# Three of eight experts in three fp16 passes, their weights split on chip

## What was changed

Experts 5, 6 and 7 (`SPLIT` and up) get fp16 products. ScalarE writes the fp16 value of each weight times 64, VectorE or GpSimd the fp16 rest, in three pieces of 128x1024 for each expert. The high halves of expert 5 are made behind ScalarE's last head copy of the attention, those of expert 6 in ScalarE's steps of experts 0 to 2 (scaled in place first, as GpSimd subtracts), those of expert 7 in its steps of experts 3 to 5. The low halves of experts 5 and 7 are VectorE's, those of 6 GpSimd's. The layer's input and the hidden values are split into two fp16 halves too. A product is then high x high, low x high and high x low, into a down accumulator of its own for these experts. Semaphores and the new names for them (one hunk) are left out of the diff.

```diff
@@ -52,6 +52,7 @@
     FH = F // C
     ST = 2
     LATE = 4
+    SPLIT = 5
 
     with ExitStack() as ctx:
         def sb(name, shape, dt=F32):
@@ -181,19 +182,21 @@
         xT32 = over(C * N)
         qT = over(KN).rearrange("p (t n) -> p t n", t=KC)
         v32 = over(H * DH // 2)
+        lg = over(KN).rearrange("p (t n) -> p t n", t=KC)
+        lookup = base
         gate = over(KN).rearrange("p (t n) -> p t n", t=KC)
         pos = over(KN).rearrange("p (t n) -> p t n", t=KC)
         N1 = N + 1
         KN1 = KC * N1
         fl = over(KN1).rearrange("p (t n) -> p t n", t=KC)
         fr = over(KN).rearrange("p (t n) -> p t n", t=KC)
-        lg = over(KN).rearrange("p (t n) -> p t n", t=KC)
         shift16 = over(KN1 // 2, I16).rearrange("p (t n) -> p t n", t=KC)
         even = over(KN1 // 2, I16).rearrange("p (t n) -> p t n", t=KC)
         mask = over(len(BITS) * KN1 // 2, I16).rearrange("p (b t n) -> p b t n", b=len(BITS), t=KC)
         tab = over(2 * KN1).rearrange("p (a t n) -> p a t n", a=2, t=KC)
         drop = over(KN1).rearrange("p (t n) -> p t n", t=KC)
         toward = over(2 * KN).rearrange("p (k t n) -> p k t n", k=2, t=KC)
+        lookup_end = base
         aT = over(KN).rearrange("p (u n) -> p u n", u=KC // 2)
         oT = over(KN).rearrange("p (r u n) -> p r u n", r=2, u=KC // 2)
         hmax = over(KC)
@@ -210,6 +213,21 @@
         hid = over(2 * FH).rearrange("p (k n) -> p k n", k=2)
         hidT = over(2 * C * P).rearrange("p (k c n) -> p k c n", k=2, c=C)
 
+
+        x3T16 = sb("x3T16", [P, 2, C * N], F16)
+        hidT16 = sb("hidT16", [P, 2, 2, C, P], F16)
+        half_words = GU + DN
+        assert lookup + 2 * half_words <= lookup_end
+        split_of = [arena2[:, lookup:lookup + half_words], arena2[:, lookup + half_words:lookup + 2 * half_words],
+                    flat_of[SPLIT - LATE][:, 0:half_words]]
+        gu16 = [t[:, 0:GU].bitcast(F16).rearrange("p (a c h n) -> p a c h n", a=2, c=C, h=C) for t in split_of]
+        dn16 = [t[:, GU:GU + DN].bitcast(F16).rearrange("p (a k c n) -> p a k c n", a=2, k=F // P, c=C) for t in split_of]
+
+        def pieces(e, a):
+            k = e - SPLIT
+            flat32 = flat_of[e - LATE]
+            return ([(flat32[:, c * GU // C:(c + 1) * GU // C], gu16[k][:, a, c].rearrange("p h n -> p (h n)")) for c in range(C)]
+                    + [(flat32[:, GU:GU + DN], dn16[k][:, a].rearrange("p k c n -> p (k c n)"))])
 
         in_x, in_const, in_wqk, in_cols, in_iw, in_wv, in_wih, in_whh = (
             sem(n) for n in ("in_x", "in_const", "in_wqk", "in_cols", "in_iw", "in_wv", "in_wih", "in_whh"))
@@ -274,6 +294,7 @@
         UP = [bank[:, k, :] for k in range(UPS)]
         HT = [bank[:, 3 + k, 0:C * P] for k in range(2)]
         OUT = bank[:, 5, 0:P]
+        OUT16 = bank[:, 7, 0:P]
 
         SPREAD_AT = 4
         halves = ((0, TA), (TA, MT))
@@ -389,6 +410,16 @@
 
             ln_scale(2)
 
+            def low_half(e, which, ready):
+
+                w32, lo = pieces(e, 1)[which]
+                hi = pieces(e, 0)[which][1]
+                pool.wait_ge(w_hi, ready)
+                pool.tensor_tensor(lo, w32, hi, ALU.subtract).then_inc(w_lo_pool, 1)
+
+            for i in range(3):
+                low_half(SPLIT + 1, i, 3 + i + 1)
+
 
         @block.scalar
         def _(act):
@@ -558,23 +589,51 @@
             take_heads(0)
             take_heads(1)
 
+            def high_half(e, which):
+
+                w32, hi = pieces(e, 0)[which]
+                act.wait_ge(in_ex[e], 32)
+                if e == SPLIT + 1:
+                    act.activation(w32, w32, ACT.Copy, scale=WS).then_inc(w_scaled, 1)
+                    act.wait_ge(w_scaled, which + 1)
+                    act.activation(hi, w32, ACT.Copy).then_inc(w_hi, 1)
+                else:
+                    if e == SPLIT + 2:
+                        act.wait_ge(w_lo, 3)
+                    act.activation(hi, w32, ACT.Copy, scale=WS).then_inc(w_hi, 1)
+
+            act.wait_ge(cope_added, 2)
+            for i in range(3):
+                high_half(SPLIT, i)
+
 
             act.wait_ge(ln_turned, 3)
             act.activation(x3T, T, ACT.Copy).then_inc(x3T_done, 1)
+            act.wait_ge(x3T_done, 1)
+            act.activation(x3T16[:, 0], x3T, ACT.Copy).then_inc(x3_hi, 1)
+
             def take_hidden(e):
                 act.wait_ge(hT_full, e + 1)
-                act.activation(hidT[:, e % 2].rearrange("p c n -> p (c n)"), HT[e % 2], ACT.Copy).then_inc(hT_done, 1)
+                if e < SPLIT:
+                    act.activation(hidT[:, e % 2].rearrange("p c n -> p (c n)"), HT[e % 2], ACT.Copy).then_inc(hT_done, 1)
+                else:
+                    act.activation(hidT16[:, e % 2, 0].rearrange("p c n -> p (c n)"), HT[e % 2], ACT.Copy).then_inc(hT_done, 1)
 
             for e in range(E):
                 act.wait_ge(up_full, e + 1)
                 if e > 1:
                     act.wait_ge(sg_done, e - 1)
-                act.activation(th[:, e % 2], UP[e % UPS][:, 0:FH], ACT.Tanh, scale=0.5).then_inc(th_done, 1)
+                act.activation(th[:, e % 2], UP[e % UPS][:, 0:FH], ACT.Tanh,
+                               scale=0.5 if e < SPLIT else 0.5 / WS).then_inc(th_done, 1)
                 if e == 0:
                     act.wait_ge(e2_in, 1)
                     act.activation(top[:, 3:4], top[:, 2:3], ACT.Exp).then_inc(e2_out, 1)
+                if e < 3:
+                    high_half(SPLIT + 1, e)
                 if e > 1:
                     take_hidden(e - 2)
+                if 2 < e < 6:
+                    high_half(SPLIT + 2, e - 3)
             take_hidden(E - 2)
             take_hidden(E - 1)
 
@@ -904,11 +963,27 @@
                 pe.wait_ge(in_ex[e], 32)
                 if e >= UPS:
                     pe.wait_ge(hid_done, e - UPS + 1)
-                for c in range(C):
-                    for h in range(C):
-                        last = pe.matmul(UP[e % UPS][h * N:(h + 1) * N], x3T[:, c * N:(c + 1) * N],
-                                         gu_of(e)[:, c, h].rearrange("p g n -> p (g n)"), start=(c == 0),
-                                         stop=(c == C - 1))
+                if e < SPLIT:
+                    for c in range(C):
+                        for h in range(C):
+                            last = pe.matmul(UP[e % UPS][h * N:(h + 1) * N], x3T[:, c * N:(c + 1) * N],
+                                             gu_of(e)[:, c, h].rearrange("p g n -> p (g n)"), start=(c == 0),
+                                             stop=(c == C - 1))
+                else:
+                    k = e - SPLIT
+                    pe.wait_ge(x3_lo, 1)
+                    pe.wait_ge(w_hi, 3 * k + 2)
+                    if k == 0:
+                        pe.wait_ge(w_lo, 2)
+                    elif k == 1:
+                        pe.wait_ge(w_lo_pool, 2)
+                    else:
+                        pe.wait_ge(w_lo, 5)
+                    todo = [(c, a, b) for a, b in PASSES for c in range(C)]
+                    for i, (c, a, b) in enumerate(todo):
+                        for h in range(C):
+                            last = pe.matmul(UP[e % UPS][h * N:(h + 1) * N], x3T16[:, b, c * N:(c + 1) * N],
+                                             gu16[k][:, a, c, h], start=(i == 0), stop=(i == len(todo) - 1))
                 last.then_inc(up_full, 1)
 
             def turn_hidden(e):
@@ -920,11 +995,27 @@
             def down(e):
 
                 pe.wait_ge(hT_done, e + 1)
-                for f in range(F // P):
-                    h, j = divmod(f, C)
-                    for c in range(C):
-                        last = pe.matmul(OUT[c * N:(c + 1) * N], hidT[:, e % 2, j, h * N:(h + 1) * N], dn_of(e)[:, f, c],
-                                         start=(e == 0 and f == 0), stop=(e == E - 1 and f == F // P - 1))
+                if e < SPLIT:
+                    for f in range(F // P):
+                        h, j = divmod(f, C)
+                        for c in range(C):
+                            last = pe.matmul(OUT[c * N:(c + 1) * N], hidT[:, e % 2, j, h * N:(h + 1) * N], dn_of(e)[:, f, c],
+                                             start=(e == 0 and f == 0), stop=(e == SPLIT - 1 and f == F // P - 1))
+                else:
+                    k = e - SPLIT
+                    pe.wait_ge(w_hi, 3 * k + 3)
+                    if k == 1:
+                        pe.wait_ge(w_lo_pool, 3)
+                    else:
+                        pe.wait_ge(w_lo, (3, 0, 6)[k])
+                    pe.wait_ge(hT_lo, k + 1)
+                    todo = [(f, a, b) for a, b in PASSES for f in range(F // P)]
+                    for i, (f, a, b) in enumerate(todo):
+                        h, j = divmod(f, C)
+                        for c in range(C):
+                            last = pe.matmul(OUT16[c * N:(c + 1) * N], hidT16[:, e % 2, b, j, h * N:(h + 1) * N],
```

(32 more changed lines are left out.)

## What the kernel has to compute

```python
def _L0_ffn_ref(x, gate_w, gate_up_w, down_w):          # S = 64 rows a core, D = 256, E = 8, F = 512
    router_probs = jax.nn.softmax(x_flat @ gate_w, axis=-1)
    top_k_probs, top_k_idx = jax.lax.top_k(router_probs, 2)
    top_k_probs = top_k_probs / jnp.sum(top_k_probs, axis=-1, keepdims=True)
    gate_up = jnp.einsum('nd,edh->enh', x_flat, gate_up_w)
    hidden = jax.nn.silu(gate_up[..., :F]) * gate_up[..., F:]
    expert_out = jnp.einsum('enf,efd->end', hidden, down_w)
    sel = jnp.take_along_axis(jnp.transpose(expert_out, (1, 0, 2)), top_k_idx[:, :, None], axis=1)
    return jnp.sum(sel * top_k_probs[:, :, None], axis=1)
...
x = x + _L0_xattn_ref(_layernorm(x, axis=-1), ctx_1024, ...)
x = x + _L0_attn_ref(_layernorm(x, axis=-1), ...)
x = x + _L0_ffn_ref(_layernorm(x, axis=-1), L0_ffn_gate_w, L0_ffn_gate_up_w, L0_ffn_down_w)
```

## Baseline

| | before |
|---|---|
| time, median of 3 (lowest to highest) | 130.84 us (130.7 to 131.29) |
| the profiled execution's own time | 131.49 us |
| its span, first to last instruction, slowest core | 129.7 us |
| TensorE products busy | 114.9 us (89%) |
| VectorE busy | 73.1 us (56%) |
| ScalarE busy | 50.2 us (39%) |
| GpSimd busy | 22.9 us (18%) |
| mean granted TensorE clock of the eight cores | 0.973 to 1.000 |

### Its profile

How to read it: one execution, slowest core, us unless ns; L and a number is a source line. 1 busy time by engine, 2 the same in 40 slices (tenths; PEclk the granted TensorE clock), 3 DMA queues, 4 the chain that set the end, 5 groups by cost and what they waited for, 6 DMA issues and landing times.

```text
span 129.7 us, 3213 instructions; the slowest of 8 cores (127.3 to 129.7 us)
## 1 busy us (share of the span) xinstructions
PE 114.9 (89%) x1314; PEld 72.4 (56%) x1314; DVE 73.1 (56%) x243; ACT 50.2 (39%) x153; POOL 22.9 (18%) x32
## 2 busy tenths in 40 slices
PE   5559869979988999889999999958889999999992
PEld 2146647647957866587663495415465332555572
DVE  0135576998756982649727426999743484233310
ACT  3002988079123594345932027072440023222220
POOL 7010345700003209340092100000000100000000
PEclk9965799999999999999999999999999999999999
DMA  4679899997999999600001998999100000000000
GB/s 40 182 149 243 220 342 360 308 328 230 334 335 330 346 307 317 234 32 0 0 5 23 322 241 264 322 302 402 77 0 0 5 0 0 0 0 5 0 0 20
DMA packets 7756, 21.48 MB, mean 166 GB/s; under 512 B 957, under 2 KB 4799, under 8 KB 6335
## 3 DMA queue, kind: packets, MB, share of 16 engines
q1 hardware_dynamic: 7311, 20.63, 50.8%
q10 hardware_dynamic: 432, 0.66, 2.5%
HBM read 21.22 MB, written 0.07 MB: 164 GB/s over the span
## 4 chain that ended last, share of the span: by engine, by line
PE 33%; issue 24%; DVE 19%; ACT 8%; DMA 7%; SPq 6%; POOL 2%; POOLq 0%; DVEq 0%
PE bank L909 11%; DMA arena<-in_ctx_tail 7%; PE bank L926 6%; SPq L296 5%; PE bank L588 4%; ACT e L482 4%; PE bank L595 2%; PE bank L917 2%; DVE e L1032 2%; PE bank L733 2%; DVE e L1042 2%; DVE mx L1037 2%; DVE rr L1023 2%; PE bank L701 1%; DVE e L1063 1%
## 5 line engine op out<-in xcount | busy, mean ns | idle before, releaser
L595 PE MATMUL bank<-idle 128*128 128x512 f16 x121 | 31.5, 394 | 3.4 <-DVE arena L1294 1.7
L595 PEld LDWEIGHTS bank<-idle 128*128 128x128 f16 x121 | 11.4, 104 | 16.3 <-issue 3.3
L733 PE MATMUL bank<-arena,e 128*64 128x129 f32 x156 | 10.6, 278 | 1.4 <-DVE e L1063 0.8
L733 PEld LDWEIGHTS bank<-arena,e 128*64 128x64 f32 x156 | 8.4, 136 | 4.1 <-DVE e L1063 4.1
L354 POOL TENSOR_TENSOR aqk<-aqk 128x1024 f16<-128x1024 f32 x4 | 8.4, 2128 | 11.9 <-DVE e L1063 11.9
L1368 DVE SCALAR_TENSOR_TENSOR arena<-arena,bank 128x256 f32<-128x256 f32 x8 | 3.4, 419 | 10.7 <-ACT arena L572 10.7
L572 ACT ACTIVATE arena<-bank 128x256 f32<-128x256 f32 x8 | 3.1, 383 | 15.4 <-PE bank L909 15.4
L588 PE MATMUL bank<-q,arena 128*128 128x64 f16 x234 | 7.9, 193 | 0.7 <-ACT q L433 0.7
L347 POOL TENSOR_TENSOR ln_r<-ln_var,minus_half 128x1 f32<-128x1 f32 x3 | 1.7, 558 | 36.4 <-DVE ln_var L968 36.4
L588 PEld LDWEIGHTS bank<-q,arena 128*128 128x128 f16 x234 | 7.2, 98 | 1.3 <-ACT q L433 1.0
L909 PE MATMUL bank<-gu_early,arena 128*64 128x512 f32 x32 | 7.3, 597 | 0.0
(11 more groups left out here) (195 smaller groups left out, 225.3 us busy)
## 6 DMA issues: line engine op xcount, KB each, us to landing
gu_early<-in_gu SPq DMA_DIRECT2D x4, 1024.0 KB, 22.9
aqk<-in_aqk SPq DMA_DIRECT2D x1, 2048.0 KB, 15.6
dn_early<-in_dn SPq DMA_DIRECT2D x4, 512.0 KB, 23.7
aqk<-in_gu SPq DMA_DIRECT2D x2, 1024.0 KB, 10.7
arena<-in_gu SPq DMA_DIRECT2D x2, 1024.0 KB, 13.8
arena<-in_ctx_main SPq DMA_DIRECT2D x3, 512.0 KB, 11.6
av<-in_av SPq DMA_DIRECT2D x1, 1024.0 KB, 17.9
wo<-in_wo SPq DMA_DIRECT2D x1, 1024.0 KB, 20.0
```

Of the source, the lines that this page charges most:

```text
L595: pe.matmul(bank[:, b, :], idle16[:, 0:P], idle16[:], start=True, stop=True)
L733: last = pe.matmul(U[c * N:(c + 1) * N], e32[:, t], X[:, t, c], start=(t == 0), stop=(t == MT - 1))
```

## On the chip

The edit cost 1.6% of the run time.

The changed kernel took 133.16 us in the median (132.79 to 133.74), the kernel before 130.82 us. The ratio is 1.0162, with a 95% interval of 1.0121 to 1.0204: slower by 2.3 us. Medians here are over all executions; ratios and the averages of spans are over the fast ones alone, as some executions of any of these kernels fall into a slower state.

What follows compares the result with a forecast made beforehand. TensorE was taken to bound the expert stage; 2.6 us of stall plus 0.2 us at the end less 2.1 us from shorter products gave 0.7 us more, with a tail upward: 131.7 us predicted, range 130.2 to 133.3 us.

Steps and rivals of the forecast that it cites:

- The stall: Before the first down product: six weight passes ahead of ScalarE's first hidden copy start it 2.6 us later.
- 0.3 us for waits on top: ScalarE's queue from its exponential to the first hidden copy: 7.4 us of durations, with waits about 7.7 us.
- The shorter products: TensorE, expert stage: fp16 up products 0.4 us off, down products perhaps 0.3 us off, three times each; together about 2.1 us.
- 0.2 us at the end: Last down product waits for a ScalarE copy and a VectorE subtraction, nearly all hidden: 0.1 to 0.3 us more.
- the tail upward: Beyond the summed 0.7 us: the stall may cost TensorE its clock; no size given.
- The slack that the prediction gave them: Subtractions on VectorE and GpSimd have slack; no size given.
- expert 5's halves would fit ScalarE's idle time before the experts: Before the expert stage: expert 5's fp16 halves fall in ScalarE's idle time; no size given.

## Afterwards

### Why the prediction was right on the side and too low in size

**The stall: right in its place, a third too large (2.6 us for 1.92 us).** The prediction was that ScalarE, with six passes over expert 6's weights in program order ahead of the first hidden copy, would hold back the first down product by 2.6 us. It came 1.92 us later (9.81 us behind the first up product instead of 7.89 us). The whole delay reached the end. This is the main cause of the slower kernel. With the hidden copy moved ahead of the third pair of passes, nothing else changed, the kernel took 129.88 us against 131.23 us of the kernel before beside it (ratio 0.9862), where the change took 133.16 us against 130.82 us (1.0162); the stretch of the experts fell from 25.60 to 23.71 us. With the six passes alone added to the kernel before, it took 132.5 us (1.0095), and its stretch was longer by just the delay of the down product, 1.49 us. The term was mis-sized because durations were added up, with 0.3 us for waits on top that did not come. An instruction of ScalarE shows 0.38 us for a tanh or 1.06 us for a pass, but the next one starts 0.1 us before it ends, unless it needs its result as the second pass of a pair does. A step of tanh and two passes took 2.31 us (the tanhs start at 107.07 and 109.38 us), not 2.48 us, and in the end the copy came at 111.69 us and not at 112.4 us.

The prediction also took 110.17 us, the start of the first down product before, for the moment at which ScalarE's copy is there. The copy was there long before, as ScalarE's timeline of the kernel before shows:

```profile
108.04 0.39 ACT L566 ACTIVATE arena<-bank 128x256 f32<-128x256 f32 x1
```

It ended at 108.43 us; TensorE came to the down product only at 110.17 us, behind an up product and a turn of its own. So ScalarE had 1.7 us to spare there. The forecast delay doesn't depend on this, but the remedy does: with the copy behind two pairs of passes instead of three it still came in time (it ended at 109.61 us on core 3, the product began at 109.77 us).

**The shorter products: right for the up products, too large as a whole.** 2.1 us were forecast, 1.2 us of it from the up products and 0.9 us from the down products, less 0.2 us at the end. The up products of the three experts fell from 1.72 to 1.29 us, 1.29 us in all. The first fp16 down product fell from 1.02 to 0.79 us, 0.23 us. The last two gained nothing: from the start of the first of them, or of the wait that it now fills, to the last addition it was 1.95 us before (125.46 to 127.41 us) and 1.98 us after (125.91 to 127.89 us), for the last one needs a copy by ScalarE and then a subtraction by VectorE, 1.0 us with the gaps. That makes 1.5 us. In the stretch the gain is 1.41 us (25.12 to 23.71 us with the stall gone). So it went from 25.12 to 25.60 us: 1.92 us of stall, less 1.4 us. That is 0.5 us where 0.7 us was forecast, two errors that nearly cancel.

**What the sum lacked: about 1.8 us of the measured 2.3.** The sum of the terms put the time at 131.5 us, the forecast at 131.7 us, and the tail upward was named but not priced; that 133.16 us still lies within the range given is in part luck. One part of the 1.8 us is in that tail. Behind the stall TensorE's granted clock fell to 1.2 GHz on 4 of 16 traced cores, and each lost 1.68 us (stretch 27.28 us); with products on zeros in the gap this happened on none of 16. The time is that of the slowest of eight cores, so what the fall costs depends on which core it hits. In one traced execution it hit a core that ended with a span of 129.3 us while an unhit one took 130.2 us, and cost nothing. In the other it hit the slowest core (130.4 us); less 1.68 us on the hit cores, an unhit one with 129.7 us would have been the slowest, so it cost 0.7 us. Where the change and the kernel before ran side by side the slowest core's span was on average 130.1 us and 129.0 us, 1.1 us apart, 0.5 of it the stretch. But the kernel with the gap filled was not measurably faster than the change beside it (ratios to the kernel before 1.0166 and 1.014, intervals overlapping), and its slowest core's span was 130.8 us on average, no shorter. So the clock's share of the median time stays open.

The other part wasn't forecast at all: the time outside the slowest core's span. It was 1.8 us in the kernel before, hardly varying, 2.5 and 2.8 us on average in the two measurements of the change, 2.0 us with the copy moved, 2.1 and 2.3 us with the gap filled. Eight unused semaphores and two unused tensors added to the kernel before left it at 1.8 us, as did the six ScalarE passes. So it comes with something else that is new in the change, instructions, waits or the rest of the layout; which of them is open, as the traced span can't show it.

**What did not matter.** VectorE's low halves took 2.31 us instead of 1.22 us while GpSimd subtracted, and GpSimd's 3.0 us where the same shape takes 2.13 us alone. With the copy moved these durations were the same (1.22 to 2.32 us), and TensorE's chain ran through without a stop at 23.71 us. The slack that the prediction gave them was there. That expert 5's halves would fit ScalarE's idle time before the experts held too: the first up product started at 102.29 us before and after on core 7, and between 99.9 and 102.3 us before and 99.8 and 102.3 us after over the eight cores.

### What to carry to other kernels

Work that is moved "beside" a bottleneck must be put into the order of the engine that takes it. Look in that engine's queue for the next instruction that the bottleneck waits for, and put the new passes behind it, not ahead: here the order of two calls was worth 1.9 us in the stretch and turned a loss of 1.6% into a gain of 1.4%. Price such a queue by the starts in a timeline rather than by the sum of durations. A stall on TensorE may also cost its clock, on some cores only, so look at every core's stretch and not at the slowest core's alone.

### What the runs showed of the hardware

A wait of 1.85 us, with dense products on both sides of it, was enough to bring TensorE to 1.2 GHz on some cores: 4 of 16, against none of 40 where there was no wait at this place. With a wait of 1.42 us it was none of 8. With such counts the difference between the two lengths may be chance.

VectorE and GpSimd slow each other on two-input operations in SBUF. VectorE's timeline on core 7 of the changed kernel, first ahead of GpSimd's start at 107.25 us and then beside it:

```profile
106.89 1.22 DVE L1478 SCALAR_TENSOR_TENSOR arena<-arena 128x1024 f16<-128x1024 f32 x1
...
108.87 2.31 DVE L1478 SCALAR_TENSOR_TENSOR arena<-arena 128x1024 f16<-128x1024 f32 x1
...
111.94 2.31 DVE L1478 SCALAR_TENSOR_TENSOR arena<-arena 128x1024 f16<-128x1024 f32 x1
```

Its next three, for expert 7 (ns min/median/max, first to last start). The first of them, at 115.44 us, is the one of 1.90 us; the other two start after GpSimd has ended:

```profile
L1478 DVE SCALAR_TENSOR_TENSOR arena<-aqk,arena x3: 1218/1218/1896, 115.4 to 120.1; 128x1024 f16<-128x1024 f32 x3
```

GpSimd's three in a row, first in the timeline and then by duration (ns min/median/max, first to last start):

```profile
107.25 9.01 POOL L418 TENSOR_TENSOR arena<-arena 128x1024 f16<-128x1024 f32 x3 [6.34 <-ACT arena L599]
...
L418 POOL TENSOR_TENSOR arena<-arena x3: 2855/3117/3119, 107.2 to 113.1; 128x1024 f16<-128x1024 f32 x3
```

Looked at one by one, they start at 107.25, 110.06 and 113.14 us and take 2.85, 3.12 and 3.12 us. In the same kernel the same shape on GpSimd took 2.13 us in an earlier stage (line 375). The Trainium skill, "SBUF — State Buffer", "SBUF: two separate sides", says that the two engines share one pair of ports, that one of them holds it for a whole instruction, and that a VectorE operation with two inputs in SBUF needs it against a GpSimd operation that reads there. The trace agrees, and its ends show the turns. GpSimd's instructions end at 110.10, 113.18 and 116.26 us, and VectorE's next one ends 1.07 or 1.08 us behind each (111.18, 114.25 and 117.34 us), however early it had started. VectorE's end at 108.11, 111.18 and 114.25 us, and GpSimd's next one ends 1.99 to 2.01 us behind each. So each engine got through its instruction only when the other had ended its own. It cost 1.1 us on VectorE (2.31 - 1.22) and 0.7 to 1.0 us on GpSimd (2.85 or 3.12 - 2.13). ScalarE's passes stayed at 1.04 to 1.06 us beside both.
